# A loop in place of written-out rounds in TensorE's program of the last stage

## The chip, the cores and the metric

One core of a Trainium2 chip runs the whole kernel. The metric is the device time of one execution in microseconds. The engines are named as in the profile: PE (TensorE), DVE (VectorE), ACT (ScalarE), POOL (GpSimd) and SP (SyncE). Each runs its own program and they meet by semaphores.

## The reference

For x of 8 x 512 x 512 floats, xn = layernorm(x), and the output is x + attention(xn) + experts(xn):

```
attention: prev = xn shifted by one token; xk, xv, xr, xg = xn + (prev - xn) * tm
           k, v, r, g = xk Wk', xv Wv', xr Wr', xg Wg'
           wkv = scan over tokens of (a + e^(u+k) v) / (b + e^(u+k)), with a, b decayed by w
           o = (sigmoid(r) * wkv * sigmoid(g)) Wo';  layernorm(o) * ln_g + ln_b
experts:   z = rmsnorm(xn); top 4 of 32 experts by softmax(z w_router), 256 rows at most for each
           expert: (silu(z w_gate) * (z w_up)) w_down, weighted and summed per token
           shared: sigmoid(z w_shared_gate) * ((silu(z sw_gate) * (z sw_up)) sw_down), 1408 wide
           z + experts + shared
```

## The kernel before

The kernel has three stages, written by hand for each engine, with explicit semaphores. The project stage goes through the eight batch elements and makes k, v, r, g and the routing. The expert stage goes through the 32 experts. The output stage goes through the batch elements again: a round b computes the shared expert, the output projection of the attention, gathers the experts' rows and stores the result. Only the output stage is touched.

Every product is made of three products of split operands (PRODUCTS), so that a 128 x 128 by 128 x 512 block is three matmuls. In a round, TensorE runs over the NFS = 11 slices f of the shared expert's width. gate_up(b, half, f, r) (L2162) makes slice f of the gate and up products in two PSUM banks, 12 matmuls each (L2176). down(b, half, f) (L2180) adds slice f's share to four banks, 12 matmuls (L2190). It follows one slice behind, so that the order is gate_up(f + 1), down(f). attention(b) (L2211) makes the output projection in four tiles of 12 matmuls (L2207). A round is 264 + 132 + 48 = 444 matmuls. At a round's end PE already does slice 0 of the next round.

Around each slice the other engines work in turn: ACT makes silu of the gate (L1816), DVE multiplies with the up product (L1932, hidden), ACT makes the high part (L1827), and DVE the low part (L1938, hidden_lo), for which down waits by h_lo. DVE also runs the scan and the sums of the gathered rows between these.

What PE waits for is written with counts that grow over the whole stage, such as b * NFS + f. In the round b = 0 there are further waits for weights that are split only then, and zero(b) asks for b being the integer 0.

SP, POOL, ACT and DVE go through the rounds by the helper rounds (L1524): round 0 written out, then a hardware loop (Fori) of three passes with the rounds 2r + 1 and 2r + 2, then round 7 written out. In the loop b is a register expression, half is 1 or 0, and r is the loop's register. PE alone has all eight rounds written out, with b an integer. Both other stages run loops on PE too: the project stage one of two passes with two batch elements each (L257), the expert stage one of 14 passes with two experts each (L1144).

```
    def rounds(eng, one_round):
        one_round(0, 0, True, 0)
        with eng.Fori(0, B // 2 - 1) as r:
            one_round(r * 2 + 1, 1, True, r)
            one_round(r * 2 + 2, 0, True, r + 1)
        one_round(B - 1, 1, False, B // 2 - 1)
```

Of the kernel before, what the change touches and what calls it, by code (L numbers as in the profile page):

```python
# [27 lines left out]
B, T, C = 8, 512, 512  # L28
# [18 lines left out]
def wait(eng, sem, value):  # L47

    if not (isinstance(value, int) and value <= 0):
        eng.wait_ge(sem, value)  # L50
# [1396 lines left out]
def output_stage(nc, bank, keep, d, shared):  # L1447
# [76 lines left out]
# [9 lines that stand above are left out]
    def zero(b):  # L1533
        return isinstance(b, int) and b == 0
# [626 lines left out]
    def tensor(pe):  # L2161
        def gate_up(b, half, f, r):  # L2162
            n = b * NFS + f
            i = (half * NFS + f) % 2
            if f == 0:
                pe.wait_ge(zT_loaded, (b + 1) * 2 * 16)
            for which, into, free, done in ((G, gp, silu_made, gate_done), (U, up, h_made, up_done)):
                if zero(b):
                    pe.wait_ge(piece_lo[which], f + 1)
                elif which == U:  # L2170
                    pe.wait_ge(wu_loaded[i], (r * NFS + (half * NFS + f - NFS) // 2 + 1) * 16)
                wait(pe, free, n)
                w = wg[f] if which == G else wu[i]
                for q, (w_part, x_part) in enumerate(PRODUCTS):
                    for k in range(KC):
                        last = pe.matmul(into[:], w[:, w_part, k, :], zT[:, x_part, k, :],  # L2176
                                         start=(q == 0 and k == 0), stop=(q == 2 and k == KC - 1))
                last.then_inc(done, 1)

        def down(b, half, f):  # L2180
            n = b * NFS + f
            i = (half * NFS + f) % 2
            pe.wait_ge(h_lo, n + 1)
            if zero(b):
                pe.wait_ge(piece_lo[D], f + 1)
            for j in range(NT):
                if f == 0:
                    wait(pe, total_made, (b - 1) * NT + j + 1)
                for q, (h_part, w_part) in enumerate(PRODUCTS):
                    last = pe.matmul(yp[j][:], h[:, i, h_part, j * P:(j + 1) * P], wd[f][:, w_part, :],  # L2190
                                     start=(f == 0 and q == 0), stop=(f == NFS - 1 and q == 2))
                if f == NFS - 1:
                    last.then_inc(y_done, 1)
            if f < NFS - 1:
                last.then_inc(h_used, 1)

        def project_out(b, j):
            n = b * NT + j
            if j == 0:
                pe.wait_ge(al_made, (b + 1) * KC)  # L2200
                if zero(b):
                    pe.wait_ge(wo_lo, KC)
                    pe.wait_ge(shared["e_y_made"], E * NCT)
            wait(pe, o_made, n - 1)
            for m in range(KC):
                for q, (x_part, w_part) in enumerate(PRODUCTS):
                    last = pe.matmul(ob[j % 2][:], att[m][:, x_part, j * P:(j + 1) * P], wo[m][:, w_part, :],  # L2207
                                     start=(m == 0 and q == 0), stop=(m == KC - 1 and q == 2))
            last.then_inc(o_done, 1)

        def attention(b):  # L2211
            pe.wait_ge(h_lo, b * NFS + NFS - 1)
            for j in range(NT):
                project_out(b, j)

        def one_round(b, half, more, r):
            for f in range(NFS - 1):
                gate_up(b, half, f + 1, r)
                if not more and f == NFS - 2:
                    attention(b)  # L2220
                down(b, half, f)
            if more:
                attention(b)
            down(b, half, NFS - 1)
            if more:
                gate_up(b + 1, 1 - half, 0, r + half)

        def main():
            gate_up(0, 0, 0, 0)
            for b in range(B):  # L2230
                one_round(b, b % 2, b < B - 1, b // 2)

        return main

# [152 lines left out]
```

## Time and profile before

| | us |
|---|---|
| median of three runs | 1692.39 (1688.99 to 1695.61) |
| the profiled execution's own time | 1695.61 |
| its span | 1693.8 |
| PE busy | 1647.0 |
| DVE busy | 1272.6 |
| POOL busy | 836.7 |
| ACT busy | 697.7 |

The span is what the profiler sees between the first and the last instruction, the own time is that of the same execution as timed. Busy is the union of the times of an engine's instructions. A matmul's end is modelled, so that two matmuls in a row overlap: the pace is read from starts. Register, branch and semaphore instructions are not shown and don't count as busy.

### The profile page before, as it was taken

What the parts mean: (1) busy time and instruction counts of PE and PEld (TensorE: products, weight loads), DVE (VectorE), ACT (ScalarE), POOL (GpSimd) and SP (SyncE); (2) the same over time, 40 slices, a digit from 0 to 9 for tenths busy, and PEclk for the clock granted to TensorE, in tenths of its full rate; (3) what the DMA queues carried; (4) which work ended last, traced back from release to release, by engine and by line L of the source; (5) the groups of instructions that cost most, each with busy time, mean ns of one, the idle gap of its engine ahead of it and who ended that gap; (6) DMA issues with size and microseconds to landing.
All of it is one profiled execution on the core that took longest, in us unless ns stands there. A gap on an engine that the chain in (4) does not pass through costs nothing.

```text
span 1693.8 us, 26093 instructions
## 1 busy us (share of the span) xinstructions
PE 1647.0 (97%) x8512; PEld 1402.2 (83%) x8512; DVE 1272.6 (75%) x1863; ACT 697.7 (41%) x1216; POOL 836.7 (49%) x691
## 2 busy tenths in 40 slices
PE   6999999998999999999998999999999999999999
PEld 4777888876999999999986788888788888888887
DVE  7989999997756555655579687676777768687776
ACT  5746555653766666666653212121221212112121
POOL 4587777774444444444457444251433525243351
PEclk9999999999999999999999999999999999999999
DMA  4544343424766666666687655454545343433431
GB/s 156 194 155 174 125 156 141 149 100 181 253 240 244 239 241 234 228 228 230 239 278 230 234 176 162 174 182 148 179 143 178 104 155 119 155 107 114 166 99 52
DMA packets 122420, 299.06 MB, mean 177 GB/s; under 512 B 19996, under 2 KB 31260, under 8 KB 117728
## 3 DMA queue, kind: packets, MB, share of 16 engines
q1 hardware_dynamic: 103104, 263.82, 43.6%
q0 software_dynamic: 18944, 33.66, 6.9%
q8 instruction: 44, 0.72, 0.2%
q10 hardware_dynamic: 288, 0.52, 0.1%
q14 instruction: 40, 0.33, 0.1%
HBM read 233.34 MB, written 81.35 MB: 186 GB/s over the span
## 4 chain that ended last, share of the span: by engine, by line
PE 74%; DVE 15%; issue 6%; ACT 2%; POOL 2%; another core or an unknown queue 0%; DMA 0%; DVEq 0%; POOLq 0%; ACTq 0%; SPq 0%
PE bank L2176 25%; PE bank L1400 16%; PE bank L2190 13%; PE bank L1427 8%; PE bank L2207 5%; PE bank L1024 4%; DVE mixf L719 3%; PE bank L1392 2%; DVE bank L687 1%; DVE st L667 1%; DVE mix L726 1%; DVE zT_lo L694 1%; DVE s_wg L2027 1%; PE bank L958 1%; DVE sr L740 1%
## 5 line engine op out<-in xcount | busy, mean ns | idle before, releaser
L1024 PE MATMUL bank<-mix,w 128*128 128x512 f32 x1488 | 353.7, 394 | 12.8 <-DVE ekv L735 7.6
L1024 PEld LDWEIGHTS bank<-mix,w 128*128 128x128 f32 x1488 | 277.0, 189 | 76.3 <-DVE ekv L735 5.8
L2176 PE MATMUL bank<-s_zT,s_wu 128*128 128x512 f32 x1056 | 256.7, 392 | 9.9 <-DVE bank L1932 9.9
L2190 PE MATMUL bank<-s_wd,s_h 128*128 128x512 f32 x1056 | 254.0, 390 | 1.1 <-DVE s_h L1938 1.1
L2176 PE MATMUL bank<-s_zT,s_wg 128*128 128x512 f32 x1056 | 253.7, 389 | 0.0
L2176 PEld LDWEIGHTS bank<-s_zT,s_wu 128*128 128x128 f32 x1056 | 199.5, 189 | 53.4 <-issue 11.9
L2190 PEld LDWEIGHTS bank<-s_wd,s_h 128*128 128x128 f32 x1056 | 198.4, 188 | 42.9 <-DVE s_h L1938 1.7
L2176 PEld LDWEIGHTS bank<-s_zT,s_wg 128*128 128x128 f32 x1056 | 198.2, 188 | 41.1
L1210 POOL TENSOR_TENSOR e_wg<-e_g_in,e_wg 128x1408 fp32r<-128x1408 f32 x31 | 100.7, 3249 | 212.6 <-ACT e_wg L1234 212.6
L1707 POOL DMA_INDIRECT s_picked<-y_rows,s_slot x128 | 140.6, 1099 | 78.3 <-DVE s_total L1988 39.1
L1816 ACT ACTIVATE s_act_g<-bank 128x512 f32<-128x512 f32 x88 | 52.5, 597 | 288.6 <-PE bank L2176 282.2
L1827 ACT ACTIVATE s_h<-bank 128x512 fp32r<-128x512 f32 x80 | 47.9, 598 | 263.5 <-DVE bank L1932 260.4
L1400 PE MATMUL bank<-e_xT,e_wu 128*128 128x256 f32 (+1 forms) x1152 | 152.1, 282 | 0.0
L1400 PE MATMUL bank<-e_xT,e_wg 128*128 128x256 f32 (+1 forms) x1152 | 152.1, 282 | 0.0
L1400 PEld LDWEIGHTS bank<-e_xT,e_wg 128*128 128x128 f32 (+1 forms) x1152 | 144.3, 180 | 2.6
L374 POOL TENSOR_TENSOR mix<-mixf,mix 128x512 fp32r<-128x512 f32 x88 | 118.4, 1358 | 50.3 <-ACT mix L498 49.3
L1400 PEld LDWEIGHTS bank<-e_xT,e_wu 128*128 128x128 f32 (+1 forms) x1152 | 142.1, 180 | 0.0
L1427 PE MATMUL bank<-e_wd,e_h 128*128 128x512 f32 (+1 forms) x576 | 140.1, 396 | 0.0
L1988 DVE SCALAR_TENSOR_TENSOR s_total<-s_picked,s_rec,s_total 128x512 f32<-128x512 f32 x128 | 136.9, 1070 | 3.4
L388 POOL DMA_INDIRECT slot_tokens<-token,slot x112 | 119.3, 1065 | 33.9 <-issue 24.3
L1427 PEld LDWEIGHTS bank<-e_wd,e_h 128*128 128x128 f32 (+1 forms) x576 | 106.2, 189 | 21.4
L1727 POOL TENSOR_TENSOR s_att<-s_gate,s_att 128x512 fp32r<-128x512 f32 x32 | 46.2, 1445 | 156.7 <-ACT s_att L1845 156.7
(188 smaller groups left out, 2489.3 us busy)
## 6 DMA issues: line engine op xcount, KB each, us to landing
s_wu<-wu_split SPq DMA_DIRECT2D x77, 512.0 KB
e_g_in<-in_w_gate SPq DMA_DIRECT2D x32, 704.0 KB
e_u_in<-in_w_up SPq DMA_DIRECT2D x32, 704.0 KB
e_d_in<-in_w_down SPq DMA_DIRECT2D x32, 512.0 KB
y_rows<-e_y SPq DMA_DIRECT2D x32, 512.0 KB, 2.9
s_zT<-zT_parts SPq DMA_DIRECT2D x16, 1024.0 KB, 6.8
zT_parts<-zT_hi SPq DMA_DIRECT2D x8, 1024.0 KB
zT_parts<-zT_lo SPq DMA_DIRECT2D x8, 1024.0 KB
```

The lines of the kernel that those rows point to most:

```text
L374: pool.tensor_tensor(mix[:, i % 2, k, 1, :], mixf[:, k, :], mix[:, i % 2, k, 0, :].bitcast(F32), ALU.subtract).then_inc(lo_made, 1)
L388: pool.indirect_dma_start(d["slots"], bass.IndirectOffsetOnAxis(ap=slot[:, half, at:at + 1], axis=0), token[:, half, at // TOPK:at // TOPK ...
L1024: last = pe.matmul(pj[m][:], w[i][:, w_part, k, m * P:(m + 1) * P], mix[:, i % 2, k, x_part, :], start=(k == 0 and q == 0), stop=(k == KC ...
L1210: pool.tensor_tensor(wg[half][:, 1, :], g_in[half][:], wg[half][:, 0, :].bitcast(F32), ALU.subtract).then_inc(wg_lo, 1)
L1400: last = pe.matmul(gu[f][0:m, which, :], w[half][:, w_part, k * F + f0:k * F + f0 + m], xT[half][:, x_part, k, :], start=(q == 0 and k == ...
L1427: last = pe.matmul(yp[c][:], h[0:m, f, h_part, c * P:(c + 1) * P], wd[half][0:m, w_part, f, :], start=(f == 0 and q == 0), stop=(f == NF - ...
L1707: pool.indirect_dma_start(picked[:, k, :], None, d["y_flat"], bass.IndirectOffsetOnAxis(ap=slot[:, j * TOPK + k:j * TOPK + k + 1], axis=0) ...
L1816: act.activation(act_g[:, i, :], gp[:], ACT.Silu).then_inc(silu_made, 1)
L1988: dve.scalar_tensor_tensor(total[:, j, :], picked[:, k, :], rec[:, at:at + 1], total[:, j, :], ALU.mult, ALU.add).then_inc(picked_used, 1)
L2176: last = pe.matmul(into[:], w[:, w_part, k, :], zT[:, x_part, k, :], start=(q == 0 and k == 0), stop=(q == 2 and k == KC - 1))
L2190: last = pe.matmul(yp[j][:], h[:, i, h_part, j * P:(j + 1) * P], wd[f][:, w_part, :], start=(f == 0 and q == 0), stop=(f == NFS - 1 and q ...
L2207: last = pe.matmul(ob[j % 2][:], att[m][:, x_part, j * P:(j + 1) * P], wo[m][:, w_part, :], start=(m == 0 and q == 0), stop=(m == KC - 1 a ...
```

## The change

TensorE's program of the output stage is no longer written out for all eight rounds but goes through them by rounds, as the other engines do. The rounds 1 to 6 become a loop of three passes with two rounds each. The arguments of each round are the same as before in value: b, half = b % 2, more = b < 7, r = b // 2. The counts that PE waits for in these rounds, and the count for wu_loaded from r, are computed in registers. zero(b) is false in the loop as it was for those rounds.

```diff
         def main():
             gate_up(0, 0, 0, 0)
-            for b in range(B):
-                one_round(b, b % 2, b < B - 1, b // 2)
+            rounds(pe, one_round)
 
         return main
```

## Rows read from the trace of the kernel before

**Rows 1.** The page's busy times and chain; busy times of 870 to 1693.8 us.

```profile
PE 1647.0 (97%) x8512; PEld 1402.2 (83%) x8512; DVE 1272.6 (75%) x1863; ACT 697.7 (41%) x1216; POOL 836.7 (49%) x691
PE 74%; DVE 15%; issue 6%; ACT 2%; POOL 2%; another core or an unknown queue 0%; DMA 0%; DVEq 0%; POOLq 0%; ACTq 0%; SPq 0%
...
870.00:1693.80 823.80, 809.43 (x3552) 667.70 (x3550) 630.84 (x688) 163.49 (x269) 347.94 (x309) 1.00 0.46 153
```

**Rows 2.** PE's groups, output stage (busy, mean ns, idle before); its waits from 970.

```profile
L2176 PE MATMUL bank<-s_zT,s_wu 128*128 128x512 f32 x1056 | 256.7, 392 | 9.9 <-DVE bank L1932 9.9
L2190 PE MATMUL bank<-s_wd,s_h 128*128 128x512 f32 x1056 | 254.0, 390 | 1.1 <-DVE s_h L1938 1.1
L2176 PE MATMUL bank<-s_zT,s_wg 128*128 128x512 f32 x1056 | 253.7, 389 | 0.0
L2207 PE MATMUL bank<-s_wo,s_att 128*128 128x512 f32 x384 | 88.3, 389 | 0.0
...
PE bank L2190 <- DVE s_h L1938: 1.1, 1, 1.1
```

**Rows 3.** PE in order of time where rounds 1, 3, 5, 7 begin.

```profile
984.32 2.88 PE L2176 MATMUL bank<-s_zT,s_wg 128*128 128x512 f32 x12
...
1185.60 2.88 PE L2176 MATMUL bank<-s_zT,s_wg 128*128 128x512 f32 x12
...
1191.04 2.88 PE L2176 MATMUL bank<-s_zT,s_wg 128*128 128x512 f32 x12
1193.76 2.88 PE L2176 MATMUL bank<-s_zT,s_wu 128*128 128x512 f32 x12
1197.73 3.02 PE L2190 MATMUL bank<-s_wd,s_h 128*128 128x512 f32 x12 [1.10 <-DVE s_h L1938]
...
1388.30 2.88 PE L2176 MATMUL bank<-s_zT,s_wg 128*128 128x512 f32 x12
...
1589.65 2.88 PE L2176 MATMUL bank<-s_zT,s_wg 128*128 128x512 f32 x12
```

**Rows 4.** DVE in order of time behind rounds 2, 4 and 6.

```profile
1191.45 0.67 DVE L1932 TENSOR_TENSOR bank<-s_act_g,bank 128x512 f32<-128x512 f32 x1
1196.99 0.69 DVE L1938 TENSOR_TENSOR s_h<-bank,s_h 128x512 fp32r<-128x512 f32 x1 [4.87 <-issue]
...
1398.34 0.69 DVE L1938 TENSOR_TENSOR s_h<-bank,s_h 128x512 fp32r<-128x512 f32 x1 [3.52 <-issue]
...
1596.85 0.69 DVE L1938 TENSOR_TENSOR s_h<-bank,s_h 128x512 fp32r<-128x512 f32 x1 [0.66 <-ACT s_h L1827]
```

**Rows 5.** Project loop on PE: order of time; waits of 224 to 323 us.

```profile
211.76 22.18 PE L1024 MATMUL bank<-mix,w 128*128 128x512 f32 x96
...
310.40 22.21 PE L1024 MATMUL bank<-mix,w 128*128 128x512 f32 x96
...
PE bank L958 <- ACT xn L456: 0.6, 2, 0.3
```

**Rows 6.** Expert loop on PE: windows (length, busy), and order of time.

```profile
472.60:499.80 27.20, 27.20 (x197) 1.00 0.66 235
499.80:527.10 27.30, 27.30 (x198) 1.00 0.66 237
...
489.21 1.58 PE L1400 MATMUL bank<-e_xT,e_wg 128*128 128x256 f32 x12
490.63 1.58 PE L1400 MATMUL bank<-e_xT,e_wu 128*128 128x256 f32 x12
```

**Rows 7.** DMA queues: whole; 126 to 224; 224.3 to 323; 470 to 829; 870 on; 1184 to 1587.

```profile
q8 instruction: 44, 0.72, 0.2%
...
q0 software_dynamic: 1056, 0.02, 0.8%
q8 instruction: 3, 0.05, 0.2%
...
q1 hardware_dynamic: 6048, 14.68, 39.8%
q0 software_dynamic: 1024, 0.02, 0.8%
...
q1 hardware_dynamic: 21434, 70.25, 53.0%
q0 software_dynamic: 4320, 14.16, 12.8%
...
q8 instruction: 28, 0.46, 0.2%
...
q8 instruction: 14, 0.23, 0.2%
```

## The prediction

> **What bounds the kernel now.** I read the page first, its busy times and its chain: PE is busy 1647.0 of 1693.8 us, and the chain that ended last is 74% PE. A line of the diff touches only PE's program in the output stage, so I asked next for that stretch alone. From 870 us to the end PE holds 809.43 of 823.80 us, as 3552 matmuls [rows 1]; the reader is to see that no other engine comes near it there (DVE 630.84). Then the list of PE's waits: 9.9 us behind DVE L1932, and from 970 us on, where round 0 is over but for its end, one single wait of 1.1 us behind DVE L1938 [rows 2]. The 9.9 us lie in round 0, whose code doesn't change. So in the stretch that changes, PE starts one matmul after the other at one pace: 12 matmuls every 2.72 us (1191.04 to 1193.76), 0.2267 us each [rows 3]. Nothing can be gained there but that 1.1 us. What can be lost is anything that keeps PE's instruction stream from running.
>
> The row to learn from is the first matmul of a pair of rounds. It starts at 984.32, 1185.60, 1388.30 and 1589.65 [rows 3]: 201.28, 202.70 and 201.35 us apart. 888 matmuls at 0.2267 us are 201.3. So the second pair is 1.42 us too long, the third 0.07. The place is just behind the end of b = 2, where DVE's own loop jumps back: DVE sits idle 4.87 us before L1938 with no one to wait for ("issue"). At the second jump, behind b = 4, it is 3.52 us, and at the place of the same code behind b = 6, where the loop is left and nothing jumps, 0.66 us [rows 4]. So a jump back in this stage cost DVE 4.21 us and 2.86 us of standing still. PE is hurt by the first only, since L1938 then ends too late for the down product that waits for it (1197.73).
>
> **The change part by part.** It removes the written-out rounds b = 1 to 6 from PE's program and adds a loop of three passes of two rounds. No matmul, no semaphore, no order changes.
>
> Jumps: passes end behind b = 2 and b = 4, so PE jumps back twice, at the same places as DVE. Does a jump cost PE anything? The trace has PE loops in both other stages. In the project stage the one jump lies inside a run of 96 matmuls that takes 22.18 us, and the same run two rounds later, at the loop's end, takes 22.21 [rows 5]: it cost nothing. In the expert stage a pass of two experts is 27.2 to 27.3 us of PE with no idle time (jumps near 475.6 and 502.8), 13 jumps in all [rows 6]. So a jump to code that is at hand is free for PE.
>
> Is the code at hand? The packets of the instruction queues tell. q8 moves about 16 KB a packet (44 packets, 0.72 MB); 28 of them fall in the output stage [rows 7], and 3552 matmuls with as many weight loads are 7104 instructions, about 254 per packet: q8 is PE's. In the second pass of the project loop (224.3 to 323 us) and in all of the expert loop q8 has no packet: those bodies stay in the core. The project body is two rounds that needed 3 packets per 98 us [rows 7]. From 1184 to 1587 us, four rounds, q8 moves 14 packets [rows 7], so the new body of two rounds is 7 packets of code already before its register arithmetic, 112 KB, over twice what the trace shows to be kept. I take it that the start of the body is gone when PE jumps, and is loaded again.
>
> Price of such a jump, x: the trace has none on PE. The nearest rows are DVE's 4.21 and 2.86 us [rows 4]. Above, x is 4.87 us, DVE's whole idle time. Below, it is 0: PE's instructions are issued ahead of a busy array, and what was issued still runs while code is loaded. Nothing excludes the low end, and nothing makes a gain out of it. DVE, too, stood idle only for what its issued work didn't cover, but it had less than one 0.67 us instruction left; PE has as many matmuls as it is ahead. I take the middle of nothing and 4.21, 2.1 us.
>
> [...]
>
> Now the sum. Behind b = 2, x takes the place of the 1.42 us that DVE's jump costs today (both stall together, the later one counts): 2.1 - 1.42 = 0.7. Behind b = 4: 2.1 - 0.07 = 2.0. Together +2.7 us. Bounds: x = 0 gives 0; x = 4.87 at both gives 9.74 - 1.49 = 8.2.
>
> Waits with a register: 55 waits a round now need b * 11 + f and the like, computed on PE's queue before the instruction that waits. I cost them at nothing. What hides them is that matmul work is queued ahead; the row is the expert loop, where 26 such waits per pass leave PE with 27.2 of 27.2 us busy, at half the length of matmul (1.42 us for 12) [rows 6]. If that cover were gone, each would cost at most what the shortest repeated idle in the project loop is, 0.3 us (L958 behind ACT xn, two times in that pass) [rows 5].
>
> Behind PE's longer wait nothing is queued but its own stream; DVE, ACT and SP wait for PE's gate_done, up_done, o_done and y_done, and shift with it. DVE's late L1938 gets that time back.
>
> Sum against the profiled execution: its time is 1695.61, a span of 1693.8 and 1.8 around it. 1695.61 + 2.7 = 1698.3. The profiled one lies 3.22 above the median of three, so the median I forecast is 1692.39 + 2.7 = 1695.1.
>
> **The rivals.**
> A: the jump is wholly hidden (x below what PE has issued ahead), or the body stays in the core. For it: PE's 14 jumps so far show nothing [rows 5, 6]. Against: 7 packets of code instead of 3, and DVE's idle rows. Time: 1692.4.
> B, slower: waits on registers hold PE's sequencer. Six looped rounds have 11 gate-up, 11 down and 4 projection steps each, 156 steps. From 8.5 / 156 = 0.055 us a step on it decides; at 0.3 us each it is 47 us, 1739. For it: L958's 0.3 us. Against: the expert loop. A weaker form is that the block behind the jump's target is late too, each jump paying twice: 4 x 4.21 - 1.49 = 15.3 us, 1707.7.
> C, faster: fewer instruction packets leave the loads of weights more room. Against: no PE idle behind a transfer exists in the stage, 14 packets are 0.2% of the queues' time [rows 7], and the only idle time to win is 1.5 us: 1690.9, no change that can be told.
>
> **How the numbers follow.** A measurement of this kernel can tell about 0.5%, 8.5 us. Forecast 0.55 (1693 to 1700.6); A 0.30; B 0.11, of which 0.02 stays under 8.5 us; C as a small gain 0.02, and 0.02 for a gain over 0.5% by something I don't see. Faster 0.02, same 0.89, slower 0.09. Range: the low end is A less the 3 us by which the shown runs stray, 1689.5; the high end is the upper bound of x, 1692.4 + 8.2 = 1700.6, rounded to 1701, which leaves B out.
>
> **What the changed profile would show.** PE idle by "issue" or a gap before gate_up(3, 1) and gate_up(5, 1), near 1191 and 1394 us, of about 2 us each, and DVE's waits of 1.1 us gone. q8 packets: about 44 again if the body is loaded anew each pass, about 30 if it stays (then A). Between the jumps 12 matmuls still take 2.72 us; if they take more, B. The pairs of rounds would be near 203.4 and 203.4 us. The forecast is wrong if a pair exceeds 206 us, or if PE shows idle time spread over steps.

## The result and the profile after

The changed kernel takes 1700.39 us (median of seven, 1694.39 to 1702.8) where the kernel before takes 1692.39 (median of seven). The ratio is 1.0053, interval 1.0035 to 1.0072: a small loss, 8.0 us between the medians, and the interval lies wholly above 1. I had forecast 1695.1 and "no change that can be told" with 0.89. All 25 executions of the changed kernel on record lie between 1694.39 and 1704.74 us. The ratio of slot0 below leaves out one execution, which took 2751.12 us at a mean granted clock of 0.557.

The profiled executions hardly show it: their spans are 1694.5 and 1693.8 us. The reason is the code ahead of the change, which varies from run to run: in the execution profiled after, round 1 begins 7.2 us earlier (977.12 against 984.32). In the project stage PE waits 12.6 us for L958's xn where it waited 15.0 us before, and 4.9 us for L735's ekv where it waited 7.6; in round 0 it waits 7.6 us for L1932 where it waited 9.9. Compare the rounds that changed instead. PE's groups of instructions after, in the same columns as [rows 2]:

```profile
L2176 PE MATMUL bank<-s_zT,s_wu 128*128 128x512 f32 x1056 | 257.0, 393 | 7.6 <-DVE bank L1932 7.6
L2176 PE MATMUL bank<-s_zT,s_wg 128*128 128x512 f32 x1056 | 255.7, 391 | 7.1 <-issue 7.1
L2190 PE MATMUL bank<-s_wd,s_h 128*128 128x512 f32 x1056 | 253.9, 389 | 0.0
```

A new 7.1 us of idle time stands before the gate product, and nobody is named for it but "issue". PE in order of time behind both jumps back, to be read against [rows 3]:

```profile
977.12 2.88 PE L2176 MATMUL bank<-s_zT,s_wg 128*128 128x512 f32 x12
...
1178.40 2.88 PE L2176 MATMUL bank<-s_zT,s_wg 128*128 128x512 f32 x12
1181.12 2.88 PE L2176 MATMUL bank<-s_zT,s_wu 128*128 128x512 f32 x12
1183.84 0.84 PE L2176 MATMUL bank<-s_zT,s_wg 128*128 128x512 f32 x3
1189.09 3.80 PE L2176 MATMUL bank<-s_zT,s_wg 128*128 128x512 f32 x9 [4.41 <-issue]
1192.73 2.92 PE L2176 MATMUL bank<-s_zT,s_wu 128*128 128x512 f32 x12
...
1385.89 2.88 PE L2176 MATMUL bank<-s_zT,s_wg 128*128 128x512 f32 x12
1388.61 2.88 PE L2176 MATMUL bank<-s_zT,s_wu 128*128 128x512 f32 x12
1391.52 0.96 PE L2176 MATMUL bank<-s_zT,s_wg 128*128 128x512 f32 x3
1395.13 2.25 PE L2176 MATMUL bank<-s_zT,s_wg 128*128 128x512 f32 x9 [2.65 <-issue]
...
1590.34 2.88 PE L2176 MATMUL bank<-s_zT,s_wg 128*128 128x512 f32 x12
```

The gap is not at the jump. The jump lies between the 12 matmuls of 1181.12 and those of 1183.84, and the first of the latter starts on time (1181.12 + 2.72 = 1183.84). Three matmuls run, and only then PE stands. The pairs of rounds are 201.28, 207.49 and 204.45 us, where before they were 201.28, 202.70 and 201.35: 9.38 us over what the matmuls need, against 1.49. The difference, 7.9 us, is as large as the whole loss between the medians.

The second pair's 6.21 us have two parts. The fourth matmul would start at 1183.84 + 3 x 0.2267 = 1184.52 and starts at 1189.09, 4.57 us late. The nine that follow take 1192.73 - 1189.09 = 3.64 us instead of 2.04, 1.60 us more. The stretches there, with columns length, busy (count), granted clock, DMA share, GB/s:

```profile
1184.00:1189.00 5.00, 0.68 (x4) 1.00 0.89 268
1189.00:1192.70 3.70, 3.61 (x9) 0.54 0.52 200
1192.70:1198.00 5.30, 5.30 (x25) 1.00 0.26 83
```

After the gap PE was granted 0.54 of its clock for 3.70 us, and then all of it again (1.00). Behind the second jump the first three matmuls come 0.19 us late and the fourth another 2.93 us, and the clock stays at 1.00.

The queue of PE's code, for the whole execution:

```profile
q8 instruction: 50, 0.82, 0.2%
```

50 packets, six more than before [rows 7]: the body is loaded anew in every pass, and each jump costs three packets on top. The queue's packets at the first jump, from 1180 to 1183 us and then from 1186.5 to 1190 us:

```profile
q8 instruction: 1, 0.02, 2.4%
...
q8 instruction: 1, 0.02, 1.7%
```

Between 1183 and 1186.5 us it has none, so two blocks come one after the other, the second just before PE goes on at 1189.09. The trace also records PE's branch instruction, which the timeline leaves out: it starts at 1179.88 and lasts 3.32 us, at the second jump 3.87 us, while the matmuls issued before it still run. Where the loop is left it lasts 0.08 us (shortest, median, longest in ns):

```profile
L1528 PEldq COMPARE_BRANCH  x3: 83/3324/3867, 1179.9 to 1591.9; - x3
```

DVE is idle 6.36 us at the first jump (4.87 before) and 3.82 at the second (3.52), [rows 4]:

```profile
1191.28 0.69 DVE L1938 TENSOR_TENSOR s_h<-bank,s_h 128x512 fp32r<-128x512 f32 x1 [6.36 <-issue]
...
1396.24 0.69 DVE L1938 TENSOR_TENSOR s_h<-bank,s_h 128x512 fp32r<-128x512 f32 x1 [3.82 <-issue]
```

### The profile page after: what moved, and what is told of

Read it like the earlier page. It is cut to its first block, busy times and chain, and to the rows that moved or that the text cites. A ratio compares the mean times of both kernels' runs of the same rounds, so it can differ in the third digit from the quotient of the medians.

```text
span 1694.5 us, 26244 instructions
## 1 busy us (share of the span) xinstructions
PE 1649.4 (97%) x8512; PEld 1404.6 (83%) x8512; DVE 1273.3 (75%) x1863; ACT 698.3 (41%) x1216; POOL 840.5 (50%) x691
## 3 DMA queue, kind: packets, MB, share of 16 engines
q0 software_dynamic: 18944, 33.66, 7.0%
## 4 chain that ended last, share of the span: by engine, by line
PE 76%; DVE 14%; issue 6%; ACT 2%; POOL 2%; DMA 0%; DVEq 0%; ACTq 0%; POOLq 0%; SPq 0%
PE bank L2176 26%; PE bank L1400 16%; PE bank L2190 13%; PE bank L1427 8%; PE bank L2207 5%; PE bank L1024 5%; DVE mixf L719 3%; PE bank L1392 2%; DVE bank L687 1%; DVE st L667 1%; DVE mix L726 1%; DVE zT_lo L694 1%; DVE s_wg L2027 1%; PE bank L958 1%; DVE sr L740 1%
```

## The experiments

Theory 1, formed from the gap's place: the load for the jump itself is hidden by the matmuls that PE has issued ahead. But the loop's head lies only some ten instructions ahead of the end of a code block (three matmuls and their loads are six, with register work beside them). The next block is asked for only when the target has arrived, and PE has next to nothing to do meanwhile. Rivals: waits on registers cost the time; any jump in a body of this size costs it, wherever its head lies; DVE's jump does.

### No jump taken: one_pass

```diff
-            rounds(pe, one_round)
+            one_round(0, 0, True, 0)
+            for i in range(B // 2 - 1):
+                with pe.Fori(i, i + 1) as r:
+                    one_round(r * 2 + 1, 1, True, r)
+                    one_round(r * 2 + 2, 0, True, r + 1)
+            one_round(B - 1, 1, False, B // 2 - 1)
```

> PE's rounds 1 to 6 as three loops of one pass each: all waits on registers and all loop instructions stay, no jump back is taken. Theory 1 (the loss lies in code loading behind the two jumps back; waits on registers are free): no PE idle in rounds 1 to 7 but DVE's own 1.1 us, pairs of rounds 201.3, 202.7, 201.4 us, time as before within 1.5 us, 1692 to 1694. Rival 1 (waits on registers cost the 8 us): 1700, with idle time in the pairs.

1689.85 us, ratio to before 0.9992 (0.9982 to 1.0001). The pairs are 201.28, 202.69 and 201.57 us. But the run doesn't say what I wanted of registers. The page's first line for this kernel, then for the changed one:

```profile
span 1686.8 us, 26102 instructions
```
```profile
span 1694.5 us, 26244 instructions
```

The kernel before has 26093. The nine more here can't be the register work of six rounds: with one pass the loop's register is a known number, and the counts became constants. So one_pass shows that without a jump and without register work nothing is lost, and leaves the first rival to the runs below.

### The head moved: slot0, slot200, slot232

Each is the changed kernel with the loop's first instruction put at a given place of a 256-instruction block; nothing else in the program changes. The size agrees with the packets, 7104 instructions in 28 [rows 7], 254 each, and with the gaps, which stand 24 instructions behind a head at 232 (slot232) and 17 behind one at 239 (small239, below).

```diff
-            rounds(pe, one_round)
+            one_round(0, 0, True, 0)
+            with nc.Fori(0, B // 2 - 1, engines=[pe.engine], head_slot={pe.engine: 0}) as r:
+                one_round(r * 2 + 1, 1, True, r)
+                one_round(r * 2 + 2, 0, True, r + 1)
+            one_round(B - 1, 1, False, B // 2 - 1)
```

> The changed kernel, but the head of PE's loop is placed on the first instruction of a 256-instruction code block. Theory 1 (the jump's own load is hidden behind what PE has issued; the loss comes from the head lying some ten instructions ahead of a block's end, so that the next block is asked for too late): PE idle behind the jumps 0 to 0.5 us, pairs 201.3, 202.7, 201.4, time 1692 to 1694. Rival 2 (any jump back in a body of this size costs PE 3 to 6 us wherever its head lies): pairs 207 and 204, time 1700.

> The changed kernel with the head of PE's loop 56 instructions ahead of a block's end. Theory 1 (the next block is asked for when the target block has arrived, about 6 us after the first and 4 us after the second jump's resumption at the latest, and PE works off what is left of the target block meanwhile): 56 instructions are 28 matmuls, 6.3 us, so no gap or under 0.5 us; pairs 201.3, 202.7, 201.4; time as before, within 1.5 us. Rival 2 (the next block is asked for only at the boundary, and every head that isn't on a boundary costs the same): a gap after 28 matmuls, 1700.

> The changed kernel with the head 24 instructions ahead of a block's end, where the changed kernel has about ten. Theory 1: 14 more instructions are 1.6 us more cover, so the gaps move from behind three matmuls to behind ten or eleven and shrink from 4.4 and 2.7 to about 3 and 1 us; pairs near 205 and 203, time 3 to 5 us above before. Rival 2: gaps as long as in the changed kernel, time 8 us above before.

| head at | instructions left in its block | ratio to before | PE idle by "issue" behind the jumps |
|---|---|---|---|
| as changed | 7 to 10 | 1.0053 (1.0035 to 1.0072) | 4.41, 2.65 us |
| 232 | 24 | 1.0027 (1.0013 to 1.0041) | 1.99, 0.63 us |
| 200 | 56 | 1.0009 (0.9996 to 1.0022) | none |
| 0 | 256 | 1.0001 (0.9989 to 1.0013) | 0.17 us, none |

The first row's place wasn't set. By the rule that fits the placed heads (24 instructions: one on registers, eleven matmuls, twelve weight loads) three matmuls and their loads make it seven; my count had been about ten.

slot0, PE in order of time at the first jump:

```profile
1184.06 2.88 PE L2176 MATMUL bank<-s_zT,s_wu 128*128 128x512 f32 x12
1187.11 3.03 PE L2176 MATMUL bank<-s_zT,s_wg 128*128 128x512 f32 x12 [0.17 <-issue]
1189.97 2.88 PE L2176 MATMUL bank<-s_zT,s_wu 128*128 128x512 f32 x12
1193.19 3.01 PE L2190 MATMUL bank<-s_wd,s_h 128*128 128x512 f32 x12 [0.33 <-DVE s_h L1938]
```

slot232, the same, at both jumps:

```profile
1187.28 2.66 PE L2176 MATMUL bank<-s_zT,s_wg 128*128 128x512 f32 x11
1191.92 0.39 PE L2176 MATMUL bank<-s_zT,s_wg 128*128 128x512 f32 x1 [1.99 <-issue]
...
1391.05 2.80 PE L2176 MATMUL bank<-s_zT,s_wg 128*128 128x512 f32 x11
1394.47 0.40 PE L2176 MATMUL bank<-s_zT,s_wg 128*128 128x512 f32 x1 [0.63 <-issue]
```

This settles that the head's place makes the gap. The reader is to see that the gap walks with the head: behind three matmuls in the changed kernel, behind eleven with 24 instructions left, and gone with 56. What fills the time between the two loads, 5 us at the first jump and 3 at the second in the changed kernel, no run shows. The second rival falls, since slot0 and slot200 take the same jumps in the same body. They load as much, too: q8 has 48 and 51 packets. What the jump itself costs, the x of my prediction, is read in slot0: 1187.11 is 0.33 us later than 1184.06 + 2.72, and at the second jump no idle time is listed. Yet PE's branch lasts 4.10 and 3.73 us there: the load takes its time, and issued matmuls cover it.

### The body's size: small0, small239

In rounds 1 to 6 down leaves out the first of its three partial products. A pass of the body is 888 matmuls, 888 weight loads and 79 register, wait and branch instructions, 1855 (the trace of a pass records 78 of the 79); here 88 matmuls and their loads fewer, 1679.

```diff
+                few = 0 if isinstance(b, int) else 1
-                for q, (h_part, w_part) in enumerate(PRODUCTS):
+                for q, (h_part, w_part) in enumerate(PRODUCTS[few:]):
...
-                                     start=(f == 0 and q == 0), stop=(f == NFS - 1 and q == 2))
+                                     start=(f == 0 and q == 0), stop=(f == NFS - 1 and q == 2 - few))
```

> The loop with its head on a block's first instruction and a smaller body: in rounds 1 to 6 the down product leaves out the first of its three partial products, 88 matmuls of 888, so that the body is 1679 instructions in place of 1855, 6.6 blocks in place of 7.2. Theory 1 with a store of eight blocks, one of which always goes to the block ahead: the body stays in the core, q8 shows about 30 packets in place of 48, none in the second and third pass, and PE has no gap behind the jumps. Rival: the store holds less (the trace before shows four blocks at least), q8 about 45.

> The same smaller body (down leaves out the first of its three partial products in rounds 1 to 6), head 17 instructions ahead of a block's end, so that the body lies in eight blocks and the block ahead makes nine. Theory 1 with a store of eight: the body is loaded again in each pass, q8 about 46 to 50, and the gaps behind about eight matmuls are there, 3 to 4 us and 2 us. If q8 is at 30 here too, the size of the body decides and not where it lies.

q8 of small0, then of small239:

```profile
q8 instruction: 29, 0.48, 0.1%
```
```profile
q8 instruction: 48, 0.79, 0.2%
```

The same 1679 instructions stay in the core when they lie in seven blocks, and are loaded again in every pass when they begin 17 instructions ahead of a block's end and so lie in eight. small239 has the gap, behind eight matmuls, as its head's place says, and shorter than I expected (1.75 and 1.30 us, not 3 to 4 and 2):

```profile
1163.79 2.00 PE L2176 MATMUL bank<-s_zT,s_wg 128*128 128x512 f32 x8
1167.54 1.19 PE L2176 MATMUL bank<-s_zT,s_wg 128*128 128x512 f32 x4 [1.75 <-issue]
```

So a loop without a hint kept seven blocks here and not eight. PE's branch lasts 0.22 and 0.21 us in small0, and 3.63 and 3.53 in small239. Their times are of one execution each, 1633.57 and 1630.63 us, and tell nothing: small0's is the longer, though it has no gap.

### A hint for the jump: hint, hint239

The loop of the changed kernel with the argument hint_back_edge=True. hint239 has head_slot 239 too. In the trace of hint the argument is one more instruction of PE, 0.03 to 0.05 us long, at the head of each of the three passes (979.78, 1180.79 and 1383.49 us):

```profile
L2231 PEldq BRANCH_PREFETCH_HINT  x3: 31/31/50, 979.8 to 1383.5; - x3
```

What it does to the target is measured in hint239, whose body is loaded in every pass and lies in nine blocks. q8 in its second pass (1179.4 to 1384.7 us), then in that of slot232 (1183.3 to 1386.8), which has nine blocks and no hint:

```profile
q8 instruction: 9, 0.15, 0.3%
```
```profile
q8 instruction: 10, 0.16, 0.3%
```

The third passes have nine and ten again. In the 10 us behind the jump hint239 has one packet (1180.58) and slot232 two (1184.31 and 1188.61), and PE's branch lasts 0.36 us against 3.48. So the target's block was at hand at the jump: hint239's last packet ahead of it comes at 1175.08, 4.40 us before. That the target is loaded there in the place of the block behind the loop is my reading, and the exit agrees: hint239 leaves the loop at 1586.47 and loads a block at 1588.41, and slot232 loads none in the 10 us behind its own exit.

> The changed kernel with a hint at the loop's head that names the jump back, so that the target block is loaded ahead. Theory 1: the load of the target, 3.3 us, no longer stands ahead of the load of the next block, so the gap after three matmuls shrinks from 4.4 to about 1 us and from 2.7 to about 0; pairs about 203 and 201.5, time 1693 to 1695. Rival 2: since the target is at hand, all of the 8 us are gone and no gap after three matmuls is left.

> The full body with the hint, head 17 instructions ahead of a block's end, so that 1856 instructions lie in nine blocks. With a store of eight blocks even the hinted loop must load again: q8 well over 30, and gaps like those without the hint but shorter, since the target is loaded ahead. If the hint alone keeps the body whatever its place, q8 is 30 and there is no gap.

hint: 0.9994 (0.9985 to 1.0003), no "issue" idle time on PE in the looped rounds. The expectation was wrong in its mechanism: I thought it would shorten two loads, and it removed nearly all of them. q8 of hint, and of hint239:

```profile
q8 instruction: 30, 0.49, 0.1%
```
```profile
q8 instruction: 50, 0.82, 0.2%
```

In hint not one packet of q8 falls between 1160 and 1580 us: the full body of 1856 instructions, at least 7.25 blocks, stayed, and PE's branch lasts 0.24 and 0.22 us. In hint239 it must lie in nine blocks, and it is loaded again in each pass. Even there the hint hides the loads: PE has no "issue" idle time, and its branch lasts 0.36 and 0.44 us. I had expected shorter gaps, not none. But hint239 isn't free of loss, though its ratio is 1.0007 (0.9996 to 1.0018). DVE stood 5.83 us at its own jump, PE waited for it, and then PE's clock was halved too, so that its second pair takes 205.30 us against 202.70 before. PE there, and the stretch behind the wait:

```profile
1191.18 4.59 PE L2190 MATMUL bank<-s_wd,s_h 128*128 128x512 f32 x12 [2.14 <-DVE s_h L1938]
...
1191.40:1194.70 3.30, 3.30 (x9) 0.50 0.28 112
```

Together with small0 and small239 this gives bounds for what PE keeps: with the hint a body of nine blocks doesn't stay; without it seven blocks stay and eight don't. That eight stay with the hint is likely but not shown, since the head of hint's loop was not set, and at the changed kernel's place its body would reach into a ninth block. What speaks for eight is where its packets of the first pass come: the fifth comes 470 matmuls behind the loop's head in hint and in slot0, and 486 behind it in the changed kernel. It also means that hint may have moved the head as well as hinted the jump; that the hint by itself hides the loads is shown by hint239, whose head has the place at which small239 has its gap. That the block behind the loop, fetched ahead without a hint, takes the eighth place is the reading that fits all four; it wasn't tried by itself.

### DVE's own jump: dve_out, both_hint

dve_out is the kernel before with DVE's rounds written out (the same edit the other way round, in vector); both_hint has the hint on PE's loop and on DVE's.

> The kernel before with DVE's eight rounds written out as well. If DVE's idle 4.9 and 3.5 us behind rounds 2 and 4 are code loading at its jump, both fall to 0.66 us, PE's wait of 1.1 us goes, and the second pair of rounds is 201.3 us; time 1.5 us less than before, about 1691. Rival 3 (DVE is late there for another reason, the gathers or the stores): the idle times stay.

> The hint on PE's loop and on DVE's loop. The kernel that loads the least and, if the hint works for DVE as for PE, has no stall at either jump: DVE's idle times behind rounds 2 and 4 fall from 4.9 and 3.5 to 0.7 us, PE has no wait from round 1 on, all pairs of rounds are 201.3 us; time 1.5 us below before, as with DVE's rounds written out. If DVE's stall isn't a load of its loop head, it stays at 4.9 and 3.5.

dve_out 0.9996 (0.9988 to 1.0005), both_hint 0.9999 (0.9988 to 1.0009). The trace shows what the times can't: in both, PE waits for nothing in the looped rounds, and the second pair is as short as the others. both_hint, DVE behind round 2, and PE there:

```profile
1190.33 0.69 DVE L1938 TENSOR_TENSOR s_h<-bank,s_h 128x512 fp32r<-128x512 f32 x1 [0.75 <-issue]
```
```profile
1185.78 2.88 PE L2180 MATMUL bank<-s_zT,s_wu 128*128 128x512 f32 x12
1188.50 2.88 PE L2180 MATMUL bank<-s_zT,s_wg 128*128 128x512 f32 x12
1191.22 2.88 PE L2180 MATMUL bank<-s_zT,s_wu 128*128 128x512 f32 x12
1193.94 2.88 PE L2194 MATMUL bank<-s_wd,s_h 128*128 128x512 f32 x12
```

So [rows 4]'s idle times were DVE's code loading: the queue q14 has 40 packets before and with the hint on PE alone, and 30 in both_hint. The gain, 1.49 us of 1690, is no larger than what these intervals leave open to each side, so the times can't tell it. This run is also the answer to the first rival: both_hint has 26250 instructions, all of the register work, and PE's matmuls follow at 0.2267 us through all six looped rounds.

### Why the first jump is the dearer: no_rows, again

no_rows is the changed kernel with bounds_check=0 in gather, so that the experts' rows are left out of the result; q0 moves 16.92 MB in it, and 33.66 in again. again is the changed kernel itself.

> The changed kernel, but the gathers of the output stage bring no rows (their bound is set so that all but row 0 are skipped; the experts' rows are left out of the result). Around the first jump the gathers moved about 1 MB in 11 us, around the second 0.02 MB, and the first jump's loads took longer in every kernel. If the traffic of the gathers is why, the gap at the first jump falls from 4.4 us to that of the second, 2.7 us, the clock doesn't fall behind it, and DVE's idle time from 6.4 to 3.8 us. If they stay, the first jump is longer for another reason.

> The changed kernel once more, as the neighbour of the one above: gaps behind three matmuls of 4 to 5 us with the clock at half behind it, and 2 to 3.5 us, if these are fixed by the program; others if they depend on chance.

Groups of PE behind the jumps, in again and then in no_rows:

```profile
1189.01 3.53 PE L2176 MATMUL bank<-s_zT,s_wg 128*128 128x512 f32 x9 [4.78 <-issue]
...
1394.82 2.23 PE L2176 MATMUL bank<-s_zT,s_wg 128*128 128x512 f32 x9 [2.74 <-issue]
```
```profile
1191.56 3.77 PE L2176 MATMUL bank<-s_zT,s_wg 128*128 128x512 f32 x9 [2.39 <-issue]
...
1399.16 4.00 PE L2176 MATMUL bank<-s_zT,s_wg 128*128 128x512 f32 x9 [3.96 <-issue]
```

again repeats PE's gaps of the changed kernel (4.78 and 2.74 against 4.41 and 2.65), but not DVE's idle time at the first jump, which is 4.64 us where it was 6.36. Without the gathered rows the first gap falls to 2.39, as expected, and DVE's idle time there to 3.83. But the second rises to 3.96, and the clock is halved behind both, which I had not expected. no_rows took 1702.23 us, again 1695.94, in one execution each: leaving the rows out gained nothing. One execution can't separate these. The time of a code load isn't fixed by the program alone (PE's branch at the first jump lasts 3.32 us in the changed kernel and 4.01 in again), but whether other transfers are to blame stays open.

So does what decides whether the clock falls. In these traces gaps of 4.41, 4.78, 3.96 and 2.39 us were followed by half the clock (0.54, 0.59, 0.50 and 0.54 in the 3.5 to 3.9 us behind them), and so was PE's wait of 2.14 us for DVE in hint239 (0.50); gaps of 2.65, 2.74, 1.99 and 0.63 us and small239's of 1.75 and 1.30 us were not (1.00 behind each). The length of the gap alone doesn't decide it, since 2.14 us was enough once and 2.74 not.

## Why the prediction was wrong, point by point

**What bounds the stage.** Right. PE's matmuls at 0.2267 us were all of it, and the loss is PE standing still.

**A jump to code at hand is free; waits on registers cost nothing.** Right both, shown by both_hint, the first also by small0, where PE's branch lasts 0.22 us and no gap follows.

**The body is gone when PE jumps.** Right for the changed kernel. My reason, over twice what the trace showed to be kept, was weaker than it read: seven blocks stay, this body has 7.2 and, with its head near a block's end, lies in nine.

**The price x of a jump, 2.1 us each.** This is the step that failed, and with it the sum of +2.7 us. I took one load for each jump and a price between nothing and 4.87 us. The first load, for the target, costs 0.33 us and less (slot0): there rival A had the right mechanism, PE's issued matmuls cover it. What costs is the load of the next block, which comes after the first, when the head lies near its block's end: 4.57 us at the first jump, and 2.93 at the second. I had it as a "weaker form" inside rival B, as 4 x 4.21 us without cover, and gave all of B 0.11. It should have been a case of its own, since the place of the head in its block decides, and I had made no attempt to work it out.

**The bound of 8.2 us.** The jumps came to 6.21 and 3.17 us where I had allowed 4.87 for each; the loss, 7.9 us, fell just inside. The first is above DVE's whole idle time because 1.60 us of it is the halved clock, which no term had. That the range held the time was luck: the median lies 0.6 us below its upper end, reached by a load and a clock that the bound wasn't made from, and 13 of the 25 executions on record lie above 1701. My own sign of being wrong, a pair over 206 us, came: the second pair took 207.49.

**That two stalls at one place overlap.** Right: PE's wait for L1938 is gone after. DVE's idle time in the same place was 6.36 us and not 4.87, but in again it was 4.64, so no run shows that PE's load lengthens DVE's.

**The instruction packets.** Half right: about 44 or about 30 was the choice, and 50 came. PE's branch to code that had to be loaded lasted 3.32 us (changed kernel), to code at hand 0.22 (small0). The six packets more are three for each such jump.

**Chances.** 0.89 for "can't be told" rested on a sum of 2.7 us. With 7.9, near the 8.5 that I took as the limit, it could have been no more than a coin's toss, and the interval of seven runs, 0.2% to each side, was finer than the 0.5% I had set.

## What to carry to other kernels

A loop on PE cost nothing here as long as its code stayed in the core (small0, hint). When it doesn't stay, ask how far its head is from the end of a code block: the load for the jump hid behind issued matmuls (0.33 us left in slot0), and the load of the block after it didn't (4.57 us in the changed kernel). On DVE, which had one instruction of 0.67 us at most left [rows 4], its own jump showed as 4.87 us of idle time. Move the head (slot0, slot200) or hint the jump (hint): either gave back all 8 us here within the intervals. To find such a loss, don't look at the jump: look for idle time by "issue" a few instructions behind it, and count the packets of the instruction queue by pass.

## What was not expected of the hardware

The hint did more than load the target early (hint239's branch of 0.36 us): with it a body of 1856 instructions had no packet at all in two passes, 30 in the whole kernel, where without it the changed kernel took 50. And a pause of PE in a stretch of dense matmuls can cost more than its length: behind 4.41 us idle, nine matmuls took 3.64 us instead of 2.04, at 0.54 of the clock.
